# Row numbers become byte offsets on VectorE, and SyncE fetches twenty tiles of a graph layer in place of four

## The chip, the cores and the metric

The kernel runs on one core of one Trainium2 chip. The metric is the device time of one execution in microseconds (us). Engines are named as the profile names them: PE (TensorE), DVE (VectorE), ACT (ScalarE), POOL (GpSimd) and SP (SyncE); SPq and ACTq are the queues of SP and ACT.

## The reference

One layer of a graph network over 50,000 nodes (160 features each) and 50,000 edges, sorted by destination, and a layer norm over the result. Cut to what matters:

```python
h = silu(edge_attr_8 @ fc_w1 / sqrt(8));  weight = h @ fc_w2 / 8          # per edge, 192
f_s, f_v = fctp(x_s, x_v, node_vec1, lin1_w0, lin1_w1)                    # per node
gs, gv = f_s[src], f_v[src]                                              # rows fetched by source
feat = concat(m0a, m0b, m1a, m1b)                                        # products of gs, gv, edge_attr_4, weight
mid = segment_sum(feat, dst, 50000) / 4                                  # added up by destination
conv = fctp(mid, lin2_w0, lin2_w1);  angle = 0.1 * (mid_s @ lin3_w) / sqrt(96) * node_vec1
sc = fctp(x, sc_w0, sc_w1)
out = layernorm(x + cos(angle) * sc + sin(angle) * conv)
```

## The kernel before

The edges stand in 392 tiles of 128 (391 of them hold edges), two tiles make a pair, and there are 196 pairs. The **edge stage** goes over the pairs. For each, the rows of x of its 256 sources are brought into one of X_RING = 48 slots of `x_sb`, 161 floats (node_vec1 and x) in each partition. PE transposes them (L533), multiplies by the weights (L512 to L528), DVE forms the products (L809 to L822), PE transposes and multiplies them (L492 to L505), and a matrix of equal destinations adds up rows of one destination (`combine`, L475 and L479). ACT copies each combined tile into `comb_sb` (L606), and a scatter adds it to rows of `acc` in DRAM. PE works on several pairs at a time: the combine of pair e comes in the turn after the transposes of pair e + 4. The **node stage** then goes over 98 groups of 4 x 128 nodes: it loads x and acc (SP, L306, L291, L313), multiplies, turns, normalizes and stores.

Rows of x come in three ways. `gather` (L366) is an indirect DMA of POOL, 128 rows at once, with the row numbers in `src_sb`. ACT fetches five even tiles, ACT_FETCHED, row by row: between its copies of a pair it issues twice two single-row DMAs, and for 16 rows at a time it loads the row numbers from `act_rows_sb` in SBUF into registers (`fetch_rows`, L628 and L632). SP fetches the tiles of FETCHED, which are 150, 221, 292 and 363: `fetch` (L260 to L273) loads 16 row numbers at a time from DRAM (L267) and issues a DMA for each row (L272). Even tiles are read from `xa`, odd ones from `x_odd`, whose columns stand in another order.

POOL's order is written out by hand (L384 to L397): the first 120 gathers of its own tiles, then for every pair of scatters as many gathers as spread the others evenly up to the last ten pairs; the scatters of the last pairs stand alone. A gather into a slot waits for the transposes (xt_ready) and the product q (q_done) of the pair 48 before; a scatter waits for ACT's copy (comb_copied) and for the scatter before it on its semaphore to land.

SP's order is: src_sb, the constants, 50 DMAs of zeros into acc (L256), a wait for the zeros, the four fetches, three loads of x_last, fourteen loads of x for the first node groups as their place in the ring becomes free (`ring_free`, L280), a wait for all scatters (L328), then the loads and stores of the node stage. PE and DVE wait for a pair's rows in `wait_gathered` (L98), on the semaphores of all three ways.

Of the kernel before, what the change touches and what calls it, by code (L numbers as in the profile page):

```python
# [6 lines left out]
P = 128  # L7
NS, NV, MU = 64, 96, 32
ROW = NS + NV
ROWA = ROW + 1  # L10
# [3 lines left out]
G = 4  # L14
# [12 lines left out]
LOADED = 3  # L27
STAGED = 4
Y_RING = 18
FETCHED = (150, 221, 292, 363)  # L30
LOAD_REGS = 16
ROWS_A_PAIR = 4
ACT_PAIRS = P // ROWS_A_PAIR
# [23 lines left out]


def gnn_program(nc, edge_tiles, xa, x_odd, x_last, src, src_rows, act_rows, dst, dst_rows, ea4, ea8t, constants, acc, out):
    fp32, i32, u16 = mybir.dt.float32, mybir.dt.int32, mybir.dt.uint16  # L60
    ALU, ACT = mybir.AluOpType, mybir.ActivationFunctionType
    NT = dst.shape[1]
    NPAIR = NT // 2
# [34 lines left out]
    def wait_gathered(eng, pair):  # L98

        eng.wait_ge(gathered[pair % GATHER_SEMS], gathered_up_to(pair))  # L100
        for i, n in enumerate(FETCHED):
            if n // 2 == pair:
                eng.wait_ge(fetched[i % 2], (i // 2 + 1) * P * 16)
# [12 lines left out]
    with ExitStack() as ctx:  # L116
        def sb(name, shape, dt=fp32):
            return ctx.enter_context(nc.sbuf_tensor(name, shape, dt))
# [99 lines left out]
        fetched = [sem(f"fetched{s}") for s in range(2)]  # L218
# [29 lines left out]
        @block.sync  # L248
        def _(sp):

            sp.dma_start(src_sb[:, :], src).then_inc(src_in, 16)
            sp.dma_start(constants_sb[:, :], constants).then_inc(consts, 16)
            sp.wait_ge(zeroed_tile, 1)
            for c in range(ZEROS):
                wait(sp, acc_zeroed[c % ZEROING], c // ZEROING * 16)
                sp.dma_start(acc_z[c, :, :], zeros[:, :]).then_inc(acc_zeroed[c % ZEROING], 16)  # L256
            for z in range(ZEROING):
                sp.wait_ge(acc_zeroed[z], 16 * len(range(z, ZEROS, ZEROING)))

            def fetch(i):  # L260

                n = FETCHED[i]
                g, j = n // 2, n % 2
                sp.wait_ge(xt_ready, g - X_RING + 1)
                sp.wait_ge(q_done, g - X_RING + 1)
                for first in range(0, P, LOAD_REGS):
                    rows = nc.values_load_multi_w_load_instructions(  # L267
                        src_rows[i:i + 1, first:first + LOAD_REGS], engines=[mybir.EngineType.SP],
                        min_val=0, max_val=NODES - 1, skip_runtime_bounds_check_because="an edge's source is a node of the graph")[1]
                    for r, row in enumerate(rows):  # L270
                        p = first + r
# [3 lines left out]
            for i in range(len(FETCHED)):  # L275
                fetch(i)

            def ring_free(columns):

                pairs = min(NPAIR, NPAIR - X_RING + -(-columns // (2 * ROWA)))  # L280
                sp.wait_ge(xt_ready, pairs)
                sp.wait_ge(q_done, pairs)

            def load_x_last(b):
                g, count = BATCHES[b]
                if b < LOADED:
                    ring_free((b + 1) * BATCH * G * (ROW - P))
                else:
                    over, groups = BATCHES[b - LOADED]
                    sp.wait_ge(xnt_ready, over + groups)  # L290
                sp.dma_start(xl_sb[:, b % LOADED, 0:count * P], batch_rows(x_last, b).rearrange("p j c -> p (j c)")  # L291
                             ).then_inc(xl_in[b % LOADED], 16)

            def load_x(b):
                g, count = BATCHES[b]
                if b < LOADED:
                    for i in range(count):
                        ring_free(XL_COLUMNS + (b * BATCH + i + 1) * G * ROWA)
                        sp.dma_start(xn_sb[:, b, i * G:(i + 1) * G, :], batch_rows(xa, b)[:, i * G:(i + 1) * G, :]
                                     ).then_inc(xn_in[b], 16)  # L300
                else:
                    over, groups = BATCHES[b - LOADED]
                    sp.wait_ge(x_added, over + groups)
                    sp.wait_ge(xnt_ready, over + groups)
                    sp.wait_ge(triga_done, b - LOADED + 1)
                    sp.dma_start(xn_sb[:, b % LOADED, 0:count * G, :], batch_rows(xa, b)).then_inc(xn_in[b % LOADED], 16)  # L306
# [16 lines left out]
            for b in range(LOADED):  # L323
                load_x_last(b)
            for b in range(LOADED):
                load_x(b)
# [253 lines left out]
        def _(act):  # L580
# [31 lines left out]
            def fetch_rows(k, half):  # L612
# [6 lines left out]
                first = at * ROWS_A_PAIR + half * (ROWS_A_PAIR // 2)  # L619
                if first == 0:  # L620
                    if i == 0:
                        act.wait_ge(act_rows_in, 16)
                    if g >= X_RING:
                        act.wait_ge(xt_ready, g - X_RING + 1)
                        act.wait_ge(q_done, g - X_RING + 1)
                if first % LOAD_REGS == 0:
                    q = first // LOAD_REGS
                    row_regs[:] = nc.values_load_multi_w_load_instructions(  # L628
                        act_rows_sb[q:q + 1, i, :], engines=[mybir.EngineType.Activation],
                        min_val=0, max_val=NODES - 1, skip_runtime_bounds_check_because="an edge's source is a node of the graph")[1]  # L630
# [385 lines left out]
def layouts(x, src, dst, edge_attr_4, edge_attr_8, node_vec1, sc_w0, sc_w1, lin1_w0, lin1_w1, fc_w1,  # L1016
# [47 lines left out]
    def two_tiles(w):  # L1064
# [24 lines left out]

        "x_last": np.ascontiguousarray(xa[:, 1 + P:]),  # L1090
        "src": src_p,
        "src_rows": np.ascontiguousarray(src_p.T[list(FETCHED)]),
# [30 lines left out]
```

## Time and profile before

| | |
|---|---|
| median of 3 runs | 1553.07 us (1552.19 to 1554.31) |
| profiled execution, its own time | 1553.59 us |
| its span | 1551.3 us |
| mean granted clock of PE | 0.929 of full speed |
| busy: PE, PE's weight loads, DVE, ACT, POOL | 1265.1, 1104.0, 931.4, 810.1, 1278.1 us |
| moved by DMA | 220.81 MB, 142 GB/s on average |

The profile is of one execution. Its span runs from the first instruction to the last, and 2.3 us lie around it. Busy time counts neither waits nor the issue of DMAs on SP and ACT, nor register instructions; those of the indirect DMAs on POOL are counted. An idle time stands before the instruction that ended it, with what released it; "issue" is time in which the engine waited for nothing that the profile shows. Line numbers are those of the kernel before.

### The profile page before, as it was taken

How to read it: one execution, taken by the hardware profiler on the slowest of the kernel's cores; microseconds unless marked ns; L12 is line 12 of the kernel's file. 1: busy time of each engine (PE TensorE's matmuls, PEld its weight loads, DVE VectorE, ACT ScalarE, POOL GpSimd, SP SyncE). 2: the span in 40 equal slices, each digit the busy share in tenths (PEclk: the TensorE clock that was granted, in tenths of full speed). 3: DMA queues.
4: the chain of work that ended last, by engine and by line, in shares of the span. 5: the costliest groups of instructions: out<-in, count | busy, mean ns of one | idle time of the engine just before them, and what ended most of it. 6: DMA issues, size and time to landing. Idle time of an engine off the chain costs nothing. (4 is left out here: it accounts for less than half of the span.)

```text
span 1551.3 us, 32511 instructions
## 1 busy us (share of the span) xinstructions
PE 1265.1 (82%) x8524; PEld 1104.0 (71%) x8524; DVE 931.4 (60%) x4681; ACT 810.1 (52%) x1877; POOL 1278.1 (82%) x1043
## 2 busy tenths in 40 slices
PE   6889999999999999987787677777767719988885
PEld 5778888888888888876676566666656717777774
DVE  3556666666666666664445344444443508999998
ACT  3455555555555555553344333343333404988896
POOL 7777888888887788888788888888788769999997
PEclk9999999999999999997888788898887859999998
DMA  9993444444444444444444454445544557999984
GB/s 369 387 380 86 69 70 61 67 68 69 68 68 60 66 70 69 68 68 59 60 61 66 62 81 76 58 68 85 76 67 75 85 130 307 391 402 406 406 329 183
DMA packets 118069, 220.81 MB, mean 142 GB/s; under 512 B 18432, under 2 KB 79264, under 8 KB 114560
## 3 DMA queue, kind: packets, MB, share of 16 engines
q0 software_dynamic: 74640, 63.77, 30.4%
q1 hardware_dynamic: 30544, 137.16, 22.7%
q10 hardware_dynamic: 12704, 17.81, 4.1%
q8 instruction: 72, 1.18, 0.3%
q14 instruction: 109, 0.89, 0.2%
HBM read 121.35 MB, written 97.32 MB: 141 GB/s over the span
## 5 line engine op out<-in xcount | busy, mean ns | idle before, releaser
L379 POOL DMA_INDIRECT acc<-shared,row_sb x391 | 624.2, 1596 | 136.7 <-issue 101.2
L798 DVE TENSOR_TENSOR shared<-FPT,shared 128x192 f32<-128x192 f32 x196 | 70.1, 358 | 505.6 <-ACT shared L662 505.6
L606 ACT ACTIVATE shared<-OC,is_last 128x161 f32<-128x161 f32 x392 | 155.3, 396 | 220.0 <-PE OC L479 105.7
L475 PE MATMUL OC<-shared 128*128 128x161 f32 x784 | 197.8, 336 | 58.2 <-ACT shared L606 53.7
L366 POOL DMA_INDIRECT x_shared<-x_odd,src_sb x193 | 195.8, 1014 | 58.8 <-issue 39.6
L366 POOL DMA_INDIRECT x_shared<-xa,src_sb x189 | 190.8, 1009 | 58.1 <-issue 36.6
L533 PE MATMUL XTZ<-constants_sb,x_shared 128*128 128x128 f32 x588 | 117.5, 313 | 138.8 <-DMA x_shared<-x_odd,src_sb 138.7
L492 PE MATMUL OC<-constants_sb,shared 128*128 128x193 f32 x784 | 217.1, 361 | 0.0
L670 ACT COPY shared<-XTZ 128x384 f32<-128x384 f32 x196 | 93.9, 479 | 190.3 <-PE XTZ L533 190.1
L533 PEld LDWEIGHTS XTZ<-constants_sb,x_shared 128*128 128x128 f32 x588 | 66.3, 151 | 165.9 <-DMA x_shared<-x_odd,src_sb 147.4
L479 PE MATMUL OC<-shared 128*128 128x161 f32 x782 | 184.0, 319 | 0.0
L475 PEld LDWEIGHTS OC<-shared 128*128 128x128 f32 x784 | 128.8, 206 | 72.9 <-ACT shared L606 70.1
L770 DVE SCALAR_TENSOR_TENSOR shared<-dstrow_sb,dst_f,constants_sb 128x256 f32<-128x256 uint16 x392 | 173.6, 479 | 0.0
L700 ACT ACTIVATE shared<-shared,shift,rstd_mean 128x160 f32<-128x160 f32 x361 | 158.4, 515 | 17.1 <-DVE shift L943 17.0
L521 PE MATMUL W<-constants_sb,shared 64*128 64x192 f32 x784 | 158.2, 352 | 0.0
L494 PEld LDWEIGHTS OC<-constants_sb,shared 128*128 128x128 f32 x784 | 153.4, 208 | 0.0
L494 PE MATMUL OC<-constants_sb,shared 128*128 128x97 f32 x784 | 151.0, 277 | 0.0
L512 PE MATMUL FPT<-constants_sb,shared 128*128 128x160 f32 x784 | 140.8, 303 | 0.6 <-ACT shared L670 0.6
L479 PEld LDWEIGHTS OC<-shared 128*128 128x128 f32 x782 | 140.1, 207 | 0.0
L492 PEld LDWEIGHTS OC<-constants_sb,shared 128*128 128x128 f32 x784 | 137.6, 211 | 0.1
L648 ACT COPY shared<-OC 128x386 f32<-128x386 f32 x196 | 94.1, 480 | 79.3 <-PE OC L494 75.3
L435 POOL TENSOR_TENSOR shared<-shared,x_shared 128x640 f32<-128x640 f32 x98 | 130.0, 1327 | 0.0
(92 smaller groups left out, 2693.4 us busy)
## 6 DMA issues: line engine op xcount, KB each, us to landing
acc<-xnt_zeros SPq DMA_DIRECT2D x50, 644.0 KB, 6.4
out<-shared SPq DMA_DIRECT2D x97, 320.0 KB, 9.5
shared<-acc SPq DMA_DIRECT2D x13, 2254.0 KB, 15.8
x_shared<-xa SPq DMA_DIRECT2D x12, 2254.0 KB, 10.5
dstrow_sb<-dst_rows ACTq DMA_DIRECT2D x49, 288.0 KB
x_shared<-xa ACTq DMA_DIRECT2D x640, 0.6 KB
acc<-shared,row_sb POOLq DMA_INDIRECT x391, 3.5
x_shared<-x_last SPq DMA_DIRECT2D x13, 448.0 KB, 10.7
```

What stands on the lines that cost most here:

```text
L366: pool.indirect_dma_start(out=x_sb[:, slot, j * ROWA:(j + 1) * ROWA], out_offset=None, in_=(xa, x_odd)[j], in_offset=bass.IndirectOffsetOn ...
L379: pool.indirect_dma_start(out=acc, out_offset=bass.IndirectOffsetOnAxis(ap=row_sb[:, t:t + 1], axis=0), in_=comb_sb[:, k % RING, j, :], in ...
L475: last = nc.tensor.matmul(out_rows, same_sb[:, e % SLOTS, j, 0:P], feat_sb[:, e % SLOTS, j, 0:ROWA], start=True, stop=t == 0)
L479: last = nc.tensor.matmul(out_rows, same_sb[:, b % SLOTS, i, P:2 * P], comb_sb[:, b % RING, i, :], start=False, stop=True)
L492: nc.tensor.matmul(OUT[:, o:o + OUTW], pt_sb[:, d % 2, (2 + j) * P:(3 + j) * P], lin2_b_sb[:, :], start=True, stop=False)
L494: last = nc.tensor.matmul(OUT[:, o + NV:o + OUTW], pt_sb[:, d % 2, j * P:(j + 1) * P], lin2_a_sb[:, :], start=False, stop=True)
L512: nc.tensor.matmul(F[:, j * ROW:(j + 1) * ROW], xt_sb[:, k % 2, j * P:(j + 1) * P], lin1_a_sb[:, :], start=j == 0, stop=False)
L521: last = nc.tensor.matmul(W[:, j, 0:NW], h_sb[j * NS:(j + 1) * NS, k % 2, :], fc_w2_sb[j * NS:(j + 1) * NS, :], start=True, stop=True)
L533: last = nc.tensor.transpose(XT[:, b * P:(b + 1) * P], x_sb[:, x_slot(a), column:column + P], ident_sb[:, :])
L606: nc.scalar.activation(comb_sb[:, e % RING, j, :], COMB[:, j * ROWA:(j + 1) * ROWA], ACT.Copy, scale=is_last[:, t:t + 1]).then_inc(comb_co ...
L700: last = nc.scalar.activation(y[:, j, :], y[:, j, :], ACT.Identity, bias=shift[:, k % STAGED, n:n + 1], scale=rstd_mean[:, k % STAGED, 0, ...
L770: last = nc.vector.scalar_tensor_tensor(same_sb[:, d % SLOTS, j, :], dstrow_sb[:, chunk % ROUNDS, r:r + 2, :].rearrange("p b e -> p (b e)" ...
```

## The change

The host lays the row numbers of SP's tiles out as ACT's are, and SP loads them once into `src_rows_sb` in SBUF, its second DMA. DVE first of all multiplies both tables by 644, the bytes of a row of 161 floats (`rows_scaled`); SP waits for the first table and ACT for both. The row DMAs of both then address x as one long line of bytes, with the register as the offset. FETCHED now has twenty tiles, all odd, of pairs 52, 63, 74, 85, 97, 108, 118, 127, 135, 141, 148, 155, 162, 169, 175, 179, 183, 187, 191 and 194, on ten semaphores. SP does not wait for the zeros any more (POOL still does). The loads of x_last and of x for the first groups are interleaved with the last fetches: x_last behind fetches 15, 16 and 17, and 2, 3 and 9 loads of x behind fetches 17, 18 and 19.

```diff
-FETCHED = (150, 221, 292, 363)
+FETCHED = tuple(2 * pair + 1 for pair in (52, 63, 74, 85, 97, 108, 118, 127, 135, 141, 148, 155, 162, 169, 175, 179, 183, 187, 191, 194))
+FETCH_SEMS = 10
+LAST_AFTER = (15, 16, 17)
+FIRST_X = (0,) * 17 + (2, 3, 9)
...
+    x_bytes = [t.rearrange("n c -> (n c)").rearrange("(o c) -> o c", o=1).bitcast(u8) for t in (xa, x_odd)]
...
+        src_rows_sb = sb("src_rows_sb", [P // LOAD_REGS, len(FETCHED), LOAD_REGS], i32)
...
             sp.dma_start(src_sb[:, :], src).then_inc(src_in, 16)
+            sp.dma_start(src_rows_sb[:, :, :], src_rows).then_inc(rows_in, 16)
             sp.dma_start(constants_sb[:, :], constants).then_inc(consts, 16)
...
-            for z in range(ZEROING):
-                sp.wait_ge(acc_zeroed[z], 16 * len(range(z, ZEROS, ZEROING)))
-
-            def fetch(i):
+
+            def fetch_rows(i, q):
 
                 n = FETCHED[i]
                 g, j = n // 2, n % 2
-                sp.wait_ge(xt_ready, g - X_RING + 1)
-                sp.wait_ge(q_done, g - X_RING + 1)
-                for first in range(0, P, LOAD_REGS):
-                    rows = nc.values_load_multi_w_load_instructions(
-                        src_rows[i:i + 1, first:first + LOAD_REGS], engines=[mybir.EngineType.SP],
...
-                        sp.dma_start(x_sb[p:p + 1, x_slot(g), j * ROWA:(j + 1) * ROWA], (xa, x_odd)[j][bass.ds(row, 1), :]
-                                     ).then_inc(fetched[i % 2], 16)
...
+                rows = nc.values_load_multi_w_load_instructions(
+                    src_rows_sb[q:q + 1, i, :], engines=[mybir.EngineType.SP],
...
+                for r, row in enumerate(rows):
+                    p = q * LOAD_REGS + r
+                    sp.dma_start(x_sb[p:p + 1, x_slot(g), j * ROWA:(j + 1) * ROWA].bitcast(u8),
+                                 x_bytes[j][:, bass.ds(row, 4 * ROWA)]).then_inc(fetched[i % FETCH_SEMS], 16)
...
+            sp.wait_ge(rows_scaled, 1)
+            first_x = 0
+            for i, n in enumerate(FETCHED):
+                if n // 2 >= X_RING:
+                    sp.wait_ge(xt_ready, n // 2 - X_RING + 1)
+                    sp.wait_ge(q_done, n // 2 - X_RING + 1)
+                for q in range(P // LOAD_REGS):
+                    fetch_rows(i, q)
+                if i in LAST_AFTER:
+                    load_x_last(LAST_AFTER.index(i))
+                for g in range(first_x, first_x + FIRST_X[i]):
+                    load_first_x(g)
+                first_x += FIRST_X[i]
...
                     if i == 0:
-                        act.wait_ge(act_rows_in, 16)
+                        act.wait_ge(rows_scaled, 2)
...
                 for p in range(first, first + ROWS_A_PAIR // 2):
-                    act.dma_start(x_sb[p:p + 1, x_slot(g), j * ROWA:(j + 1) * ROWA],
-                                  (xa, x_odd)[j][bass.ds(row_regs[p % LOAD_REGS], 1), :]).then_inc(act_fetched[i % 2], 16)
+                    act.dma_start(x_sb[p:p + 1, x_slot(g), j * ROWA:(j + 1) * ROWA].bitcast(u8),
+                                  x_bytes[j][:, bass.ds(row_regs[p % LOAD_REGS], 4 * ROWA)]).then_inc(act_fetched[i % 2], 16)
...
+            dve.wait_ge(rows_in, 16)
+            nc.vector.tensor_scalar(src_rows_sb[:, :, :], src_rows_sb[:, :, :], 4.0 * ROWA, None, ALU.mult).then_inc(rows_scaled, 1)
+            dve.wait_ge(act_rows_in, 16)
+            nc.vector.tensor_scalar(act_rows_sb[:, :, :], act_rows_sb[:, :, :], 4.0 * ROWA, None, ALU.mult).then_inc(rows_scaled, 1)
             dve.wait_ge(consts, 16)
```

SP, before, inside a fetched tile, at the border of two blocks of 16 rows (ISA is the register instruction that the profile calls FUSED_REGOPS):

```order
L272 ISA
L272 DMA x_shared<-xa 1x161
L267 TENSOR_LOAD src_rows_ptr
L267 REGISTER_ALU
L267 TENSOR_LOAD src_rows
L272 ISA
L272 DMA x_shared<-xa 1x161
```

SP with the change (its own line numbers), from the zeroing on, and the piece from the end of fetch 17 to the start of fetch 18:

```order
L266 DMA acc<-xnt_zeros 128x1288 x50
L272 TENSOR_LOAD src_rows_sb
L277 DMA x_shared<-x_odd 1x644 x16
```

```order
L277 DMA x_shared<-x_odd 1x644 x16
L293 DMA x_shared<-x_last 128x896
L307 DMA x_shared<-xa 128x644 x2
L272 TENSOR_LOAD src_rows_sb
```

Of a row, only its DMA is left; of a block's border, one load; and loads of x now stand between fetches.

POOL, before, its last gathers (L366) and scatters (L379):

```order
L379 DMA acc<-shared,row_sb 51200x161 x2
L366 DMA x_shared<-xa,src_sb 128x161
L366 DMA x_shared<-x_odd,src_sb 128x161
L379 DMA acc<-shared,row_sb 51200x161 x2
L366 DMA x_shared<-xa,src_sb 128x161
L379 DMA acc<-shared,row_sb 51200x161 x2
L366 DMA x_shared<-x_odd,src_sb 128x161
L366 DMA x_shared<-xa,src_sb 128x161
L379 DMA acc<-shared,row_sb 51200x161 x21
```

POOL with the change, the same place (gathers are L379 there, scatters L392):

```order
L392 DMA acc<-shared,row_sb 51200x161 x2
L379 DMA x_shared<-xa,src_sb 128x161
L392 DMA acc<-shared,row_sb 51200x161 x2
L379 DMA x_shared<-x_odd,src_sb 128x161
L392 DMA acc<-shared,row_sb 51200x161 x2
L379 DMA x_shared<-xa,src_sb 128x161 x2
L392 DMA acc<-shared,row_sb 51200x161 x21
```

Some gathers between the scatters are gone, here that of the odd tile of pair 194; the 21 scatters at the end stand as before.

## Rows read from the trace of the kernel before

**Rows 1.** The page: busy us and instructions of each engine; POOL's slices.

```profile
PE 1265.1 (82%) x8524; PEld 1104.0 (71%) x8524; DVE 931.4 (60%) x4681; ACT 810.1 (52%) x1877; POOL 1278.1 (82%) x1043
...
POOL 7777888888887788888788888888788769999997
```

**Rows 2.** The page's groups: count | busy us, mean ns | idle before, releaser.

```profile
L379 POOL DMA_INDIRECT acc<-shared,row_sb x391 | 624.2, 1596 | 136.7 <-issue 101.2
...
L366 POOL DMA_INDIRECT x_shared<-x_odd,src_sb x193 | 195.8, 1014 | 58.8 <-issue 39.6
L366 POOL DMA_INDIRECT x_shared<-xa,src_sb x189 | 190.8, 1009 | 58.1 <-issue 36.6
```

**Rows 3.** Windows: PE, PEld, DVE, ACT, POOL, clock, DMA share, GB/s.

```profile
200.00:600.00 400.00, 374.06 (x2652) 327.92 (x2651) 260.29 (x1362) 227.93 (x531) 323.91 (x237) 1.00 0.46 67
600.00:1200.00 600.00, 452.85 (x2843) 403.93 (x2842) 284.29 (x1474) 245.82 (x569) 486.08 (x358) 0.87 0.47 69
```

**Rows 4.** PE's waits, 650 to 1230 us: us in total, times, longest.

```profile
PE XTZ L533 <- DMA x_shared<-x_odd,src_sb: 138.7, 42, 5.7
```

**Rows 5.** Groups of POOL's instructions, 160 to 1268 us.

```profile
L379 POOL DMA_INDIRECT acc<-shared,row_sb x390 | 622.5, 1596 | 136.4 <-issue 100.9 <-DMA acc<-shared,row_sb 18.7 <-ACT shared L606 11.3
L366 POOL DMA_INDIRECT x_shared<-x_odd,src_sb x132 | 136.9, 1037 | 40.2 <-issue 21.0 <-DMA acc<-shared,row_sb 15.9 <-ACT shared L606 3.0
L366 POOL DMA_INDIRECT x_shared<-xa,src_sb x129 | 133.4, 1034 | 39.3 <-issue 18.9 <-DMA acc<-shared,row_sb 15.3 <-ACT shared L606 3.7
```

**Rows 6.** Timeline of POOL, end of the edge stage: start us, us.

```profile
1244.58 1.55 POOL L379 DMA_INDIRECT acc<-shared,row_sb  x1 [0.74 <-ACT shared L606]
...
1265.95 1.55 POOL L379 DMA_INDIRECT acc<-shared,row_sb  x1 [0.79 <-DMA acc<-shared,row_sb]
```

**Rows 7.** Timeline of PE, the transposes of pair 194.

```profile
1220.76 0.90 PE L533 MATMUL XTZ<-constants_sb,x_shared 128*128 128x128 f32 x3 [5.29 <-DMA x_shared<-x_odd,src_sb]
```

**Rows 8.** Timeline of SP's queue: zeroing of acc, first fetched tile.

```profile
1.95 109.38 SPq L256 DMA_DIRECT2D acc<-xnt_zeros  x50
168.68 75.29 SPq L272 DMA_DIRECT2D x_shared<-xa  x128
```

**Rows 9.** L272 on SP, 353 to 359 us: ns min/median/max, first and last start.

```profile
L272 SPq DMA_DIRECT2D x_shared<-x_odd x15: 224/225/225, 352.9 to 358.6; - x15
L272 SPq FUSED_REGOPS  x14: 37/37/37, 353.2 to 358.5; - x14
L272 SPq MOVE x_shared<-x_odd x14: 29/29/29, 353.3 to 358.6; - x14
```

**Rows 10.** Instructions of L267 on SP, the whole span.

```profile
L267 SPq TENSOR_LOAD <-src_rows_ptr x32: 846/1112/1500, 165.6 to 813.6; - x32
L267 SPq TENSOR_LOAD <-src_rows x32: 1667/1810/2384, 166.4 to 814.8; - x32
L267 SPq ALU_OP  x31: 42/45/53, 176.8 to 814.7; - x31
```

**Rows 11.** Instructions of L628 on ScalarE's queue, the whole span.

```profile
L628 ACTq TENSOR_LOAD <-act_rows_sb x40: 1191/1199/2590, 23.6 to 937.3; - x40
```

**Rows 12.** DMA issues of the trace: count, KB each, median us to landing.

```profile
shared<-ea8t ACTq DMA_DIRECT2D x49, 32.0 KB, 2.1
```

**Rows 13.** L379 in four windows, with a fetch on SP, without, with, without.

```profile
352.00:428.00 76.00, 42.78 (x27) 1.00 0.47 69
428.00:542.00 114.00, 63.49 (x40) 1.00 0.44 64
542.00:618.00 76.00, 41.80 (x26) 1.00 0.48 70
618.00:747.00 129.00, 71.87 (x45) 0.92 0.44 64
```

**Rows 14.** Groups of DVE's instructions, 0 to 20 us.

```profile
L737 DVE TENSOR_SCALAR constants_sb<-constants_sb 96x160 f32<-96x160 f32 (+6 forms) x9 | 1.8, 244 | 9.2 <-DMA constants_sb<-constants 9.2
```

**Rows 15.** Instructions of L606 on ScalarE, the whole span.

```profile
L606 ACT ACTIVATE shared<-OC,is_last x392: 395/396/399, 34.3 to 1243.9; 128x161 f32<-128x161 f32 x196
```

More of the change, by code:

```diff
@@ L59, in gnn_program @@
 def gnn_program(nc, edge_tiles, xa, x_odd, x_last, src, src_rows, act_rows, dst, dst_rows, ea4, ea8t, constants, acc, out):
-    fp32, i32, u16 = mybir.dt.float32, mybir.dt.int32, mybir.dt.uint16
+    fp32, i32, u16, u8 = mybir.dt.float32, mybir.dt.int32, mybir.dt.uint16, mybir.dt.uint8
     ALU, ACT = mybir.AluOpType, mybir.ActivationFunctionType
@@ L102, in wait_gathered @@
             if n // 2 == pair:
-                eng.wait_ge(fetched[i % 2], (i // 2 + 1) * P * 16)
+                eng.wait_ge(fetched[i % FETCH_SEMS], (i // FETCH_SEMS + 1) * P * 16)
         for i, n in enumerate(ACT_FETCHED):
@@ L217, in gnn_program @@
         gathered = [sem(f"gathered{s}") for s in range(GATHER_SEMS)]
-        fetched = [sem(f"fetched{s}") for s in range(2)]
+        fetched = [sem(f"fetched{s}") for s in range(FETCH_SEMS)]
+        rows_in = sem("rows_in")
+        rows_scaled = sem("rows_scaled")
         act_fetched = [sem(f"act_fetched{s}") for s in range(2)]
@@ L251, in _, with zero @@
             sp.dma_start(src_sb[:, :], src).then_inc(src_in, 16)
+            sp.dma_start(src_rows_sb[:, :, :], src_rows).then_inc(rows_in, 16)
             sp.dma_start(constants_sb[:, :], constants).then_inc(consts, 16)
             sp.wait_ge(zeroed_tile, 1)
-            for c in range(ZEROS):
+            def zero(c):
                 wait(sp, acc_zeroed[c % ZEROING], c // ZEROING * 16)
                 sp.dma_start(acc_z[c, :, :], zeros[:, :]).then_inc(acc_zeroed[c % ZEROING], 16)
-            for z in range(ZEROING):
-                sp.wait_ge(acc_zeroed[z], 16 * len(range(z, ZEROS, ZEROING)))
-            def fetch(i):
+            def fetch_rows(i, q):
                 n = FETCHED[i]
                 g, j = n // 2, n % 2
-                sp.wait_ge(xt_ready, g - X_RING + 1)
-                sp.wait_ge(q_done, g - X_RING + 1)
-                for first in range(0, P, LOAD_REGS):
-                    rows = nc.values_load_multi_w_load_instructions(
-                        src_rows[i:i + 1, first:first + LOAD_REGS], engines=[mybir.EngineType.SP],
-                        min_val=0, max_val=NODES - 1, skip_runtime_bounds_check_because="an edge's source is a node of the graph")[1]
-                    for r, row in enumerate(rows):
-                        p = first + r
-                        sp.dma_start(x_sb[p:p + 1, x_slot(g), j * ROWA:(j + 1) * ROWA], (xa, x_odd)[j][bass.ds(row, 1), :]
-                                     ).then_inc(fetched[i % 2], 16)
-            for i in range(len(FETCHED)):
-                fetch(i)
+                rows = nc.values_load_multi_w_load_instructions(
+                    src_rows_sb[q:q + 1, i, :], engines=[mybir.EngineType.SP],
+                    min_val=0, max_val=(NODES - 1) * 4 * ROWA, skip_runtime_bounds_check_because="an edge's source is a node of the graph")[1]
+                for r, row in enumerate(rows):
+                    p = q * LOAD_REGS + r
+                    sp.dma_start(x_sb[p:p + 1, x_slot(g), j * ROWA:(j + 1) * ROWA].bitcast(u8),
+                                 x_bytes[j][:, bass.ds(row, 4 * ROWA)]).then_inc(fetched[i % FETCH_SEMS], 16)
             def ring_free(columns):
@@ L295, in load_x, with load_first_x @@
                 g, count = BATCHES[b]
[L296 to L306, printed above, removed]
+                over, groups = BATCHES[b - LOADED]
+                sp.wait_ge(x_added, over + groups)
+                sp.wait_ge(xnt_ready, over + groups)
+                sp.wait_ge(triga_done, b - LOADED + 1)
+                sp.dma_start(xn_sb[:, b % LOADED, 0:count * G, :], batch_rows(xa, b)).then_inc(xn_in[b % LOADED], 16)
+            def load_first_x(g):
+                b, i = LOAD_OF[g]
+                ring_free(XL_COLUMNS + (b * BATCH + i + 1) * G * ROWA)
+                sp.dma_start(xn_sb[:, b, i * G:(i + 1) * G, :], batch_rows(xa, b)[:, i * G:(i + 1) * G, :]
+                             ).then_inc(xn_in[b], 16)
             def load_acc(b):
@@ L321, in store @@
                 sp.dma_start(group_rows(out, s), y_sb[:, s % Y_RING, :, :]).then_inc(stored[s % Y_RING], 16)
[L323 to L326, printed above, removed]
+            for c in range(ZEROS):
+                zero(c)
+            sp.wait_ge(rows_scaled, 1)
[11 more added lines that the diff above has]
+                first_x += FIRST_X[i]
             for j in range(2):
@@ L629, in fetch_rows @@
                         act_rows_sb[q:q + 1, i, :], engines=[mybir.EngineType.Activation],
-                        min_val=0, max_val=NODES - 1, skip_runtime_bounds_check_because="an edge's source is a node of the graph")[1]
+                        min_val=0, max_val=(NODES - 1) * 4 * ROWA, skip_runtime_bounds_check_because="an edge's source is a node of the graph")[1]
                 for p in range(first, first + ROWS_A_PAIR // 2):
-                    act.dma_start(x_sb[p:p + 1, x_slot(g), j * ROWA:(j + 1) * ROWA],
-                                  (xa, x_odd)[j][bass.ds(row_regs[p % LOAD_REGS], 1), :]).then_inc(act_fetched[i % 2], 16)
+                    act.dma_start(x_sb[p:p + 1, x_slot(g), j * ROWA:(j + 1) * ROWA].bitcast(u8),
+                                  x_bytes[j][:, bass.ds(row_regs[p % LOAD_REGS], 4 * ROWA)]).then_inc(act_fetched[i % 2], 16)
             CHUNKS = NPAIR // CHUNK
@@ L1091, in layouts @@
         "src": src_p,
-        "src_rows": np.ascontiguousarray(src_p.T[list(FETCHED)]),
+        "src_rows": np.ascontiguousarray(src_p.T[list(FETCHED)].reshape(len(FETCHED), P // LOAD_REGS, LOAD_REGS).transpose(1, 0, 2)),
         "act_rows": np.ascontiguousarray(src_p.T[list(ACT_FETCHED)].reshape(len(ACT_FETCHED), P // LOAD_REGS, LOAD_REGS).transpose(1, 0, 2)),
```

## The prediction

> **What bounds the kernel now.** I read the page's busy shares first: in [rows 1] PE and POOL are both busy for 82% of the span, so the average does not decide between them. The slices do: POOL stands at 7 or 8 tenths in every slice up to the end of the edge stage, without a break. Next the costliest groups [rows 2]. POOL's queue holds 382 gathers of rows of x (L366) and 391 scatters into acc (L379). Busy and idle time together they make 386.6 + 116.9 + 624.2 + 136.7 = 1264 us, and the last scatter starts at 1266 us [rows 6]. So POOL issues from the start of the program to the end of the edge stage, and most of the idle time before each is "issue", in which it waits for nothing that the profile shows. Third the windows [rows 3]: from 200 to 600 us PE is busy for 94% at a granted clock of 1.00, from 600 to 1200 us for 75% at 0.87. Fourth PE's waits [rows 4]: between 650 and 1230 us it waits 138.7 us, in 42 pieces, for gathered rows. PE lives on the 60 pairs gathered beforehand, catches up, and then follows POOL. The edge stage lasts as long as POOL's queue. The node stage begins with loads of acc that need every scatter, so it starts when that queue is empty and keeps its length.
>
> **What the change takes from POOL.** FETCHED grows from 4 to 20 tiles, so POOL issues 16 gathers fewer, 366; the scatters stay. All 16 fall behind POOL's first 120 gathers, which stay 120. There a gather costs, with the idle time before it, (136.9 + 40.2 + 133.4 + 39.3) / 261 = 1.340 us [rows 5]. 16 x 1.340 = **21.4 us less**. The tail of the stage, 21 scatters in a row in both orders, does not shrink: ten steps take 1265.95 - 1244.58 us, 2.1 apiece [rows 6].
>
> What is late next? PE's transposes of pair 194 start at 1220.8 us [rows 7], and the scatters that need them, those of pair 190, at 1244.6 us [rows 6]; less 2 to 3 us for the combine and its copy that leaves about 21 us of slack. And PE can follow a faster POOL: its waits of 138.7 us shrink first. DVE and ACT are busy for 284 and 246 of 600 us [rows 3].
>
> The Trainium skill speaks against such a move: "DMA: Bandwidth & Descriptors", section "Issuing engines are not separate DMA queues", holds that the DMAs of all engines run on the same 16 DMA engines, and that another issuing engine saves only the sequencer's time of issue, usually small beside the DMA. By it the sum would stay near 1553. The trace agrees with the first half only: issue time is just what is scarce here, and the DMA engines' share is 0.46 to 0.47 [rows 3].
>
> **What it puts on SP.** SP issues 20 x 128 = 2560 single-row DMAs in place of 512. If SP is late with a tile, PE waits, then the scatters, then everything. So the cost of a tile on SP decides.
> - Before, a tile takes 75.3 us [rows 8]. Inside a block of 16 rows the step is (358.6 - 352.9) / 14 = 0.407 us: a DMA of 0.225, FUSED_REGOPS 0.037, MOVE 0.029 [rows 9], and 0.116 in three gaps of 0.039. Between blocks stand a load of the pointer, 1.112, an ALU_OP, 0.045, and a load of 16 registers from DRAM, 1.810 [rows 10], with three gaps 3.08 us. 127 x 0.407 + 0.225 + 7 x 3.08 = 73.5; the other 1.8 us of the 75.3 are not explained by these, and I keep them.
> - Afterwards the order shows no ISA row between the DMAs: FUSED_REGOPS and one gap go, 0.407 - 0.076 = 0.331. MOVE never has a row in the order; I keep it. The load reads SBUF. SP has no such row before. ScalarE has it, 16 registers from SBUF in 1.199 us [rows 11]; SP's own load from DRAM, 1.810, is the other end. I take ScalarE's, the same instruction, source and count. With its gap 1.24.
> - 128 x 0.331 + 8 x 1.24 + 1.8 = **54.1 us a tile**. Bounds: 53 (the 1.8 shrinks with the number of instructions) and 59 (the DRAM load's price).
>
> SP begins when the zeroing of acc is issued, 1.95 + 109.38 = 111.3 us [rows 8]. No ring slot is waited for: a tile needs the pair 48 before its own, and SP's tiles start later than that throughout. 111.3 + 20 x 54.1 + 3 for the loads of x in between = 1196, and 2.5 us to land (a small transfer takes 2.1 [rows 12]) make 1199. PE would reach pair 194 at 1220.8 - 21.4 = 1199.4, and with the slack nothing shifts until 1220. In terms of a tile: above (1220 - 2.5 - 3 - 111.3) / 20 = **55.2 us** each further microsecond costs 20.
>
> **The rest.**
> - Contention: SP's rows are in flight for 20 x 54 - 4 x 75 = 780 us more. In the two windows with a fetch POOL starts 53 scatters in 152 us, in the two without 85 in 243 us [rows 13]: 0.3% apart. That is 0 to 2.4 us; I take **1**.
> - ScalarE's 640 row DMAs lose FUSED_REGOPS too, 640 x 0.076 = 49 us of its queue in all. It is not the bound: nothing.
> - VectorE multiplies two small tiles and first waits for two more loads. It waited 9.2 us for the constants anyway, and such an operation takes 0.24 us [rows 14]. The bounds are 0 and some microseconds of a later start of PE. Cover: ScalarE has combined rows from 34 us on [rows 15], and POOL's scatters begin only behind 120 gathers, over 100 us later. If that cover were gone, the few microseconds would show in full.
> - SP loads nine groups of x behind its last tile; like before, they wait for PE's last transposes and are due at the node stage: hidden.
>
> **Sum.** The profiled execution took 1553.6 us (span 1551.3 and 2.3 around it). 1553.6 - 21.4 + 1 = 1533.2; the median of the runs shown is 0.5 lower, so **1532.7 us**.
>
> **Rivals.**
> 1. SP is late, and the kernel gets slower. One mechanism: the load of 16 registers on SP costs from SBUF what it costs from DRAM. At 59 us a tile the last one lands at 111.3 + 1180 + 5.5 = 1297, 77 us after 1220: 1533 + 77 = 1610. It costs from 55.2 us a tile on and turns the sign at 56.3. For it: no row of SP shows this load, and the margin is 2% of a tile, 4% to the sign. Against it: ScalarE's rows, and the 1.8 us that I charged in full. If the step kept its 0.407 a tile would take 64 us and the kernel about 1710. Chance 0.14. A rule that speaks for this rival stands in the Trainium skill, "Runtime: NRT & Kernel Launch", section "Instruction fetch mechanics": a register load costs about 200 ns a register, an estimate of 3.2 us for 16, some 70 us a tile and over 1800 us. The trace does not agree: 1.2 and 1.8 us for 16 registers.
> 2. SP is a little late, between 55.2 and 56.1 us a tile: the gain is partly eaten, 1537 to 1550. Chance 0.08.
> 3. The gain is hidden: the landing of scatters takes over, since a pair with one gather leaves only one pause between scatters on the same semaphore. For it: in the tail, without gathers, the landing already sets the pace. Against it: over the whole stage, tail included, landed scatters account for 18.7 us of the idle time before L379 [rows 5]. 1553, chance 0.04.
>
> **Chances and range.** The forecast, 1528 to 1537, has 0.74. A measurement of this kernel can tell about 0.2%, 3.1 us. Faster by over 0.2%: forecast and most of rival 2, 0.81. Within: rival 3 and the edge of 2, 0.05. Slower: rival 1, 0.14. The range reaches from 1528 (no contention, and scatters a little quicker with fewer gathers) over rival 2 to 1551; rival 1 and a little on each side are left out.
>
> **What would show it.** In the changed kernel: 366 gathers and 391 scatters on POOL, the last scatter at about 1245 us; steps of 0.33 us between SP's row DMAs, its register load at 1.2 us, a tile at 53 to 54 us; SP's last tile ending by 1200; the stretch from the last scatter to the end as long as before, 285 us. Wrong would be: a load on SP of 1.8 us or steps of 0.4; SP's last tile ending after 1220, waits of PE in the last pairs for a tile that SP fetched, and gaps between POOL's scatters behind them. A mean of L379 above 1596 ns would show contention.

## The result, and the profile after

The changed kernel takes **1540.72 us** (median of 4 runs, 1535.59 to 1544.20), the kernel before on the same chip 1553.69 (4 runs, 1552.19 to 1558.36). The ratio is 0.9913 [0.9895, 0.9932]: faster by 13 us where 20.4 were forecast (1532.7 from 1553.07). A second session (f1_again, below) gave 0.9908 [0.9885, 0.9932], 14.5 us. The profiled execution took 1542.51 us, its span is 1540.3; that of before, 1553.6 and 1551.3, is 11.0 longer.

The page of the changed kernel, POOL's three groups (count | busy us, mean ns | idle before, releaser). They answer to [rows 2]; gathers are L379 now, scatters L392:

```profile
L392 POOL DMA_INDIRECT acc<-shared,row_sb x391 | 624.1, 1596 | 143.1 <-issue 105.4
...
L379 POOL DMA_INDIRECT x_shared<-xa,src_sb x191 | 195.9, 1025 | 59.1 <-issue 35.7
...
L379 POOL DMA_INDIRECT x_shared<-x_odd,src_sb x175 | 177.2, 1013 | 53.4 <-issue 36.6
```

Busy and idle time of one engine fill its time without a rest, so they can be subtracted term by term. The sum must come out; what it tells is where the difference lies:

| POOL, us | before | after | difference | forecast |
|---|---|---|---|---|
| gathers, busy | 386.6 | 373.1 | -13.5 | -16.6 |
| idle before gathers | 116.9 | 112.5 | -4.4 | -4.9 |
| scatters, busy | 624.2 | 624.1 | -0.1 | +1 |
| idle before scatters | 136.7 | 143.1 | **+6.4** | 0 |
| sum | | | -11.6 | -20.4 |

The start of the last scatter moved just as much, from 1265.95 [rows 6] to 1254.31 (about 1245 was forecast). From its end to the end of the span are 284.4 us, before 283.8. So the node stage kept its length, and what is missing of the gain lies in the edge stage, in the idle time before scatters, and 3.1 us in longer gathers (xa: 1025 ns, before 1009; in f1_again 1012, so this part is no property of the change).

What released the scatters: waits of POOL, changed kernel, 160 to 1256 us (us in total, times, longest us):

```profile
POOL acc L392 <- issue: 105.4, 332, 0.7
...
POOL acc L392 <- DMA acc<-shared,row_sb: 23.0, 21, 2.7
POOL acc L392 <- ACT shared L619: 9.8, 22, 0.9
```

For landed scatters it was 18.7 us before, in [rows 5]. The names are rough here: ACT's copy of a tile was finished at least 19 us before its scatter wherever one waited, in this trace and in that of before, so the waits put down to ACT were not for ACT. How such a wait looks, from POOL's timeline (start us, us, then idle before in brackets), first a piece with one gather between two pairs of scatters, then one with two, and last some scatters of the tail:

```profile
1178.49 1.57 POOL L392 DMA_INDIRECT acc<-shared,row_sb  x1 [0.31 <-issue]
1180.37 1.56 POOL L392 DMA_INDIRECT acc<-shared,row_sb  x1 [0.30 <-issue]
1182.24 1.32 POOL L379 DMA_INDIRECT x_shared<-xa,src_sb  x1 [0.30 <-issue]
1186.29 1.57 POOL L392 DMA_INDIRECT acc<-shared,row_sb  x1 [2.73 <-DMA acc<-shared,row_sb]
1188.17 1.56 POOL L392 DMA_INDIRECT acc<-shared,row_sb  x1 [0.30 <-issue]
1190.04 1.02 POOL L379 DMA_INDIRECT x_shared<-xa,src_sb  x1 [0.30 <-ACT shared L619]
1191.36 0.98 POOL L379 DMA_INDIRECT x_shared<-x_odd,src_sb  x1 [0.30 <-issue]
1192.65 1.62 POOL L392 DMA_INDIRECT acc<-shared,row_sb  x1 [0.30 <-issue]
...
1231.15 1.55 POOL L392 DMA_INDIRECT acc<-shared,row_sb  x1 [0.69 <-ACT shared L619]
1233.16 1.55 POOL L392 DMA_INDIRECT acc<-shared,row_sb  x1 [0.46 <-issue]
...
1254.31 1.55 POOL L392 DMA_INDIRECT acc<-shared,row_sb  x1 [0.49 <-issue]
```

A scatter waits until the one two before it has landed, since the two share a semaphore. Two unhindered steps of 1.87 us are 3.7 us from start to start; a gather between them adds 1.35, two add 2.65. So the two starts lie 3.7, 5.1 or 6.4 us apart. Not all of this is room: by the semaphore's updates in the traces, the scatters that waited started 0.73 us or more after the landing that they waited for (the median is 0.76). That leaves a landing 3.0, 4.3 or 5.6 us. In the tail, without gathers, landings take 3.4 to 3.5 us, more than 3.0, so every step is 2.1 instead of 1.87 us, as before: (3.45 + 0.76) / 2 = 2.1. The scatter at 1186.29 waited 2.73 us behind a single gather, for one that took 6.4 us to land; behind two gathers it would have waited 1.4. Sixteen places between two pairs of scatters lost the second of their two gathers, so the places with one gather grew from 109 to 125, and those with two fell from 76 to 60. The part of the idle times before scatters that lies above the usual 0.30 us (summed over the timeline, tail of 21 scatters apart) is 9.8 us before, 17.1 after and 14.8 in f1_again; the tail has 7.9, 7.0 and 7.0. The longest of these waits stands at the same place in both traces of the changed kernel, before the scatter at 1186.29 here and in f1_again at 1181.30, 2.75 us.

SP. Its timeline in the changed kernel (as [rows 8]), one block of L277 (as [rows 9]) and its register loads over the whole span (as [rows 10], ns min/median/max):

```profile
2.02 111.73 SPq L266 DMA_DIRECT2D acc<-xnt_zeros  x50
116.43 8.66 SPq L277 DMA_DIRECT2D x_shared<-x_odd  x21
...
1125.90 51.57 SPq L277 DMA_DIRECT2D x_shared<-x_odd  x128
1177.57 42.55 SPq L307 DMA_DIRECT2D x_shared<-xa  x9
```

```profile
L277 SPq DMA_DIRECT2D x_shared<-x_odd x16: 227/228/298, 1125.9 to 1130.8; - x16
L277 SPq MOVE x_shared<-x_odd x15: 29/29/29, 1126.2 to 1130.8; - x15
```

```profile
L272 SPq TENSOR_LOAD <-src_rows_sb x160: 1132/1240/2460, 113.9 to 1171.1; - x160
```

FUSED_REGOPS is gone, a step is (1130.8 - 1125.9) / 15 = 0.33 us, the load takes 1.24. From 116.4 to 1177.5 us SP fetched 20 tiles, 53.1 us each with all that lies between. PE reaches pair 194 at 1211.2 us, 34 us after SP's last row. No wait of PE for a tile of SP stands in its list: neither under a name nor as "issue", which is how h1 below shows such a wait. The first line of the list (650 to 1225 us) is still that for POOL's gathers, 138.7 us in [rows 4]:

```profile
PE XTZ L546 <- DMA x_shared<-x_odd,src_sb: 135.0, 41, 5.9
```

### The profile page after: what moved, and what is told of

It is laid out like the page before. It is cut to its first block and busy times, and to the rows that moved or that the text cites. A ratio compares the mean times of both kernels' runs of the same rounds, so it can differ in the third digit from the quotient of the medians.

```text
span 1540.3 us, 35538 instructions
## 1 busy us (share of the span) xinstructions
PE 1262.0 (82%) x8524; PEld 1102.5 (72%) x8524; DVE 931.1 (60%) x4683; ACT 812.8 (53%) x1877; POOL 1264.5 (82%) x1027
## 5 line engine op out<-in xcount | busy, mean ns | idle before, releaser
L392 POOL DMA_INDIRECT acc<-shared,row_sb x391 | 624.1, 1596 | 143.1 <-issue 105.4
L379 POOL DMA_INDIRECT x_shared<-xa,src_sb x191 | 195.9, 1025 | 59.1 <-issue 35.7
L546 PE MATMUL XTZ<-constants_sb,x_shared 128*128 128x128 f32 x588 | 117.1, 312 | 136.7 <-DMA x_shared<-x_odd,src_sb 135.0
L379 POOL DMA_INDIRECT x_shared<-x_odd,src_sb x175 | 177.2, 1013 | 53.4 <-issue 36.6
```

Source lines behind the costliest of these rows:

```text
L379: pool.indirect_dma_start(out=x_sb[:, slot, j * ROWA:(j + 1) * ROWA], out_offset=None, in_=(xa, x_odd)[j], in_offset=bass.IndirectOffsetOn ...
L392: pool.indirect_dma_start(out=acc, out_offset=bass.IndirectOffsetOnAxis(ap=row_sb[:, t:t + 1], axis=0), in_=comb_sb[:, k % RING, j, :], in ...
L546: last = nc.tensor.transpose(XT[:, b * P:(b + 1) * P], x_sb[:, x_slot(a), column:column + P], ident_sb[:, :])
```

## The experiments

Twelve runs in three sessions. The kernel before ran in each: median 1550.11 (17 runs), 1551.38 (11) and 1555.44 (11). Ratios are to those, with 95% intervals in brackets; absolute medians of different sessions differ by some us.

What was open: where 6 to 8 us of the gain went. Two theories said that landed scatters hold POOL back: the **traffic** of 2560 row transfers makes scatters land later, or **fewer gathers** leave less room between scatters of one semaphore. A third said that the new **form** (byte offsets, the loads and products ahead) costs something by itself. All edits are to the changed kernel unless another is named.

**e1_form_only**: the new form with the old four tiles.

```diff
-FETCHED = tuple(2 * pair + 1 for pair in (52, 63, 74, ...
+FETCHED = (150, 221, 292, 363)
```

> The new form (register load from SBUF, byte offsets, loads of x behind the fetches) with the old four tiles on SP; POOL keeps its 382 gathers. All theories: no change that can be measured, ratio 0.998 to 1.002, since SP and ScalarE are not what bounds. A tile on SP takes 53 us in place of 75. If the form itself costs (VectorE's start, byte rows), the ratio is over 1.002.

1553.27 us, 1.0018 [1.0008, 1.0028]: +2.8 us by the ratio, at the upper edge of what was expected. The profiled execution does not show where: idle time before scatters 134.6, gathers 387.3 busy. These 134.6 us are 2.1 under before with the same order of gathers and scatters, so this much two traces can differ. Of the form one thing is visible, a first gather at 4.63 us.

**e2_traffic_only**: e1, and SP also fetches the 16 new tiles, into a scratch tile, while POOL gathers them as before.

```diff
+GHOSTS = tuple(n for i, n in enumerate(FETCHED) if i not in (2, 7, 12, 17))
+OWN_FETCHED = tuple(n for n in FETCHED if n not in GHOSTS)
...
+                    to = scratch[p:p + 1, i % 2, :] if n in GHOSTS else x_sb[p:p + 1, x_slot(g), j * ROWA:(j + 1) * ROWA]
```

> SP issues all 2560 rows as in the changed kernel, but the rows of 16 of the tiles go to a scratch tile, and POOL gathers those 16 itself: 382 gathers as before. Theory T (SP's traffic delays the landing of scatters, and POOL waits for them): 7 to 10 us slower than before, about 1561, idle time before scatters from landed scatters well above the 18.7 us of before. Rival F (a pair with one gather has too little between its scatters): within 2 us of before, since the gathers are all there. Both could share it: then 3 to 6.

1556.84 us, 1.0037 [1.0024, 1.0050]: 5.7 us over before, less than theory T's 7 to 10, and the transfers alone cost 2.9 us over e1 by the ratios, 3.6 by the medians. Idle time before scatters rises from 134.6 to 136.4, about half of it; the stretch from the last scatter to the end is 285.5 us, in e1 283.2. The scatters' lines of the two pages, e1 first:

```profile
L396 POOL DMA_INDIRECT acc<-shared,row_sb x391 | 624.0, 1596 | 134.6 <-issue 105.8
```

```profile
L400 POOL DMA_INDIRECT acc<-shared,row_sb x391 | 624.5, 1597 | 136.4 <-issue 107.2
```

**e3_left_out**: the 16 tiles are fetched by nobody, and their pairs compute with rows that an earlier pair left in the slot.

```diff
-                for q in range(P // LOAD_REGS):
+                for q in range(P // LOAD_REGS if n not in GHOSTS else 0):
```

> 16 of the twenty tiles are fetched by nobody (these tiles compute with old rows), so POOL issues 366 gathers and SP only 512 rows. Theory T: the full 20 to 21 us, about 1532. Rival F: the gain of the changed kernel, 12 to 13 us, about 1541. Excess idle before scatters outside the tail: T 9 to 10 us as before, F 16 to 17.

1537.51 us (1531.84 to 1538.50), 0.9903 [0.9886, 0.9919]: 12.6 us under before. Without one row transfer of the new tiles the gain still isn't 21: theory T's 1532 is missed, and the gain is the 12 to 13 us that rival F (fewer gathers) had written. Idle time before scatters:

```profile
L393 POOL DMA_INDIRECT acc<-shared,row_sb x391 | 624.8, 1598 | 139.3 <-issue 107.6
```

That is 2.6 us over before and 4.7 over e1, which has the same form. What exceeds 0.30 us outside the tail is 13.2, against 9.8 before and 8.4 in e1; F had said 16 to 17 and T 9 to 10. So fewer gathers alone bring part of the waits. By the times they bring nearly all: with the traffic the ratio is 0.9913 and 0.9908, without it 0.9903, and these intervals do not tell them apart. Whether traffic brings another part is not shown.

**e4_four_sems**: the changed kernel with four semaphores for scatters in place of two, so that a scatter waits for the one four before. The rows that are not the last of their destination go to four spare blocks in place of two, since four scatters may now be in flight.

```diff
-                if k > 0:
-                    pool.wait_ge(scattered[j], 16 * k)
+                if t >= 4:
+                    pool.wait_ge(scattered[t % 4], 16 * (t // 4))
...
-                ).then_inc(scattered[j], 16)
+                ).then_inc(scattered[t % 4], 16)
...
-            pool.iota(spare_row[:, :], pattern=[[0, NPAIR], [P, 2]], base=NODES, channel_multiplier=1).then_inc(prep, 1)
+            pool.iota(spare_row[:, :], pattern=[[0, NPAIR // 2], [P, 4]], base=NODES, channel_multiplier=1).then_inc(prep, 1)
```

> The changed kernel with the scatters on four semaphores in place of two, each with its own spare rows, so that a scatter waits for the one four before it and not two. T and F agree that the lost 8 us are waits for landed scatters: the waits outside the tail go (about 10 us) and the tail's with them (5 to 7), 1520 to 1530. If the lost time is something else (slower gathers, PE late), no change against the changed kernel: 1540.

1516.68 us (1516.18 to 1516.86), **0.9782** [0.9769, 0.9795], 21 us under e3 and below the 1520 to 1530 expected. Page and waits (160 us to the end) of this kernel:

```profile
L392 POOL DMA_INDIRECT acc<-shared,row_sb x391 | 623.6, 1595 | 119.3 <-issue 102.2
```

```profile
POOL acc L392 <- issue: 102.2, 335, 0.3
...
POOL acc L392 <- ACT shared L619: 7.0, 23, 0.3
...
POOL acc L392 <- DMA acc<-shared,row_sb: 5.5, 18, 0.3
```

119.3 us over 391 scatters is 0.305 each. No wait is longer than 0.3 us, in the tail neither: what is named as releaser there came while the engine was busy anyway. This says that all of the excess was landed scatters, provided that the spare blocks, which the edit changes too, did not make them land sooner. They did not: by the updates of the semaphores, 38 of the first 370 scatters took over 4.3 us to land here, 39 before, and the median is 3.5 us in both. Nor does traffic move these figures: 39 in e2 with it, 39 in e3 without. What the change itself is worth this run does not say yet. For that the kernel before needs the same edit.

**f1_again**: the changed kernel once more, beside the next three.

> The changed kernel itself, beside the others of this call: ratio 0.989 to 0.993 to before, as in its first timing.

1536.88 us, 0.9908 [0.9885, 0.9932]. Its page shows 140.7 us of idle time before scatters, after's 143.1, before's 136.7: +4.0 to +6.4 (over e1's 134.6 it is +6.1 to +8.5). Its scatters on the page, and its longest wait on POOL's timeline:

```profile
L392 POOL DMA_INDIRECT acc<-shared,row_sb x391 | 624.2, 1597 | 140.7 <-issue 108.0
```

```profile
1181.30 1.57 POOL L392 DMA_INDIRECT acc<-shared,row_sb  x1 [2.75 <-issue]
```

**f2_before_four**: the kernel before with the edit of e4.

> The kernel before with the scatters on four semaphores. Its profile has 9.5 us of excess idle before scatters outside the tail and 7.8 in the tail; if these are waits for landed scatters they all go: 17 us, ratio 0.989. Then the change with four semaphores (ratio 0.978) is worth 17 to 18 us over this one, near the 16 gathers at 1.30 to 1.34 us less the cost of its form.

1536.81 us, 0.9906 [0.9882, 0.9930], 14.6 us where 17 were expected. The edit alone is worth as much to the old kernel as the whole change. Its page, scatters:

```profile
L379 POOL DMA_INDIRECT acc<-shared,row_sb x391 | 624.4, 1597 | 119.1 <-issue 103.0
```

Idle time before scatters is now equal with and without the change, 119.1 and 119.3, where it was 136.7 and 143.1 with two semaphores.

**f3_form_four** and **f4_traffic_four**: e1 and e2 with the edit of e4.

> Four semaphores, four tiles on SP, the new form. The form alone cost a ratio of 1.0018 with two semaphores. If that cost lies in the start of POOL (first gather 0.3 to 0.7 us later) or anywhere but in the landing waits, it shows here too: 1 to 3 us over f2. If it was the chance of waits for landings, f3 equals f2 within 1 us.

> Four semaphores, the new form, and the 16 tiles both gathered by POOL and fetched by SP into a scratch tile. Theory T (traffic costs by delaying landings that POOL waits for): equal to f3 within 1 us, since nothing waits for a landing any more. Rival T2 (traffic slows POOL's own instructions or the node stage): 3 us over f3, as e2 was over e1.

1537.09 us, 0.9909 [0.9886, 0.9933], and 1538.06, 0.9910 [0.9886, 0.9934]. With nothing left that waits for landings, the medians put the form at 0.3 and the traffic at 1.0 us, with two semaphores at 3.2 and 3.6. The intervals here are over 3 us wide to each side, so that the costs shrink is likely and not shown.

**i1_four_again**: e4 once more, in the third session.

> The changed kernel with four semaphores once more, beside the next: ratio 0.977 to 0.980 to before.

1517.32 us, 0.9757 [0.9738, 0.9776]. So with four semaphores the change is worth 0.9782 / 0.9906 = 0.9875, 19.2 us, with e4, and 0.9850, 23.1 us, with i1; by the medians 20.1 and 19.5. The intervals leave each of these some 4 us to either side. With two semaphores it was worth 13 and 14.5. The last scatter ends at 1229.4 us (e4), in f2 at 1251.9: 22.5 us earlier.

The next two undo the change's two parts on SP, to see whether rival 1 was a real danger and at which price.

**h1_row_numbers**: row numbers in place of byte offsets, loads still from SBUF; DVE multiplies this table by 1.

```diff
-                    sp.dma_start(x_sb[p:p + 1, x_slot(g), j * ROWA:(j + 1) * ROWA].bitcast(u8),
-                                 x_bytes[j][:, bass.ds(row, 4 * ROWA)]).then_inc(fetched[i % FETCH_SEMS], 16)
+                    sp.dma_start(x_sb[p:p + 1, x_slot(g), j * ROWA:(j + 1) * ROWA],
+                                 (xa, x_odd)[j][bass.ds(row, 1), :]).then_inc(fetched[i % FETCH_SEMS], 16)
```

> The changed kernel, but SP addresses by row numbers: FUSED_REGOPS is back between its row DMAs (registers still from SBUF). A tile costs 52.9 + 128 x 0.076 = 62.6 us; the last of twenty ends at 116 + 1252 + 3 = 1371, lands 2.5 later, and PE stands for it: 1374 - 1220 = 154 us too late. 1690 us, between 1675 and 1715. If lateness on SP is hidden somewhere, less.

1712.34 us, one run: 22 over what was expected here, and 2 over the "about 1710" of the prediction. From the first row at 111.9 to the last at 1392.5 us a tile took 64.0 us with all between, where 62.6 were expected; that is why SP's last row came 21 us later than the 1371 expected. SP's timeline, the start of PE's pair 194 and of the first scatter behind it:

```profile
1330.16 62.35 SPq L277 DMA_DIRECT2D x_shared<-x_odd  x128
```

```profile
1393.58 0.87 PE L546 MATMUL XTZ<-constants_sb,x_shared 128*128 128x128 f32 x3 [48.84 <-issue]
```

```profile
1396.79 1.55 POOL L392 DMA_INDIRECT acc<-shared,row_sb  x1 [51.22 <-ACT shared L619]
```

This is what a late SP looks like: SP's last row is issued at 1392.5, PE starts 1.1 us later and POOL 4.3 us later. PE's wait stands there as "issue", since no row names the landing of SP's single rows: in such a kernel "issue" of 48.8 us is a wait. In the whole PE has 227.1 us of this kind in 6 waits, and at the profiled clock of 0.883 (after: 0.929). FUSED_REGOPS and its gap, 0.08 us a row, cost 172 us over the changed kernel, since 2560 rows stand one behind the other.

**h2_from_dram**: h1, and the row numbers come from DRAM, so the old form in full with 20 tiles.

```diff
-                    src_rows_sb[q:q + 1, i, :], engines=[mybir.EngineType.SP],
+                    src_rows[q:q + 1, i, :], engines=[mybir.EngineType.SP],
```

> As h1, and the registers are loaded from DRAM with a pointer, the whole old way for twenty tiles: 79 us a tile, last one at 116 + 1580 + 5.5 = 1702, 480 us too late: 2015 us, between 1990 and 2040.

2023.42 us, one run; 2015 was expected. The last tile is issued from 1631.05 to 1706.9 us, 75.84 a tile, and each block's border holds both loads:

```profile
L272 SPq TENSOR_LOAD <-src_rows_ptr x160: 1020/1108/2542, 111.3 to 1697.4; - x160
L272 SPq TENSOR_LOAD <-src_rows x160: 1707/1818/3468, 112.9 to 1698.6; - x160
```

So the move of 16 gathers pays only with both parts of the new form.

**i2_22_tiles**: e4 and two tiles more for SP, the odd ones of pairs 24 and 40, whose 16 blocks of rows stand between the DMAs of zeros.

```diff
             for c in range(ZEROS):
                 zero(c)
+                if c == 0:
+                    sp.wait_ge(rows_scaled, 1)
+                if c % 3 == 2 and blocks:
+                    fetch_rows(*blocks.pop(0))
```

> Four semaphores and 22 tiles: SP fetches the odd tiles of pairs 24 and 40 too, in 16 blocks between the DMAs of zeros, where it waits 94 us anyway. POOL issues 364 gathers. If SP stays in time, 2 x 1.30 = 2.6 us less than i1, ratio 0.976. If the blocks hold the zeroing up beyond POOL's first scatter at 157 us, or crowd the DMA engines that are full there, the gain is lost or turned round.

1563.37 us, 1.0054 [1.0035, 1.0072]: 46 us slower than i1, where two gathers fewer are 2.6. SP's timeline, its register loads from 20 to 60 us, and POOL's two long waits:

```profile
25.44 1.76 SPq L267 DMA_DIRECT2D acc<-xnt_zeros  x3
31.23 5.18 SPq L278 DMA_DIRECT2D x_shared<-x_odd  x16
36.47 1.90 SPq L267 DMA_DIRECT2D acc<-xnt_zeros  x3
42.49 5.16 SPq L278 DMA_DIRECT2D x_shared<-x_odd  x16
...
188.23 846.38 SPq L278 DMA_DIRECT2D x_shared<-x_odd  x2048
...
1198.98 51.46 SPq L278 DMA_DIRECT2D x_shared<-x_odd  x128
```

```profile
L273 SPq TENSOR_LOAD <-src_rows_sb x3: 3638/3903/3991, 27.2 to 50.3; - x3
```

```profile
190.03 0.94 POOL L384 DMA_INDIRECT x_shared<-xa,src_sb  x1 [32.10 <-DMA acc<-xnt_zeros]
...
1254.79 1.56 POOL L397 DMA_INDIRECT acc<-shared,row_sb  x1 [17.32 <-issue]
```

Three zeros and a block of rows take 11.3 us (31.23 to 42.49) where three zeros alone took 3 x 2.23. Over 16 blocks that is 73 us, and the zeroing ends at about 186 in place of 114. POOL waits 31.8 us more for the zeros, and once more at the end: SP's last tile is issued until 1250.4, the scatter behind it starts 4.35 us later, after 17.3 us of waiting. 31.8 + 17.0 is 49 us, less the two gathers 46. SP had no free time there after all; its margin is read from the last tile, not from gaps between zeros.

## Why the prediction came out as it did

The direction and the bottleneck were right, the size was not. The measured 1540.72 us lies outside the 1528 to 1537 that the forecast itself claimed, and inside the stated range only because that reached on over rival 2 to 1551. Rival 2, an SP that is a little late, did not happen. That its band holds the measured time is luck; the cause was that of rival 3, in part.

- **What bounds the kernel**: right. The last scatter moved by 11.6 us and the span by 11.0, and the node stage kept its length (284.4, 283.8; 283.2 to 285.5 in the traces of e1 to f4 and i1).
- **16 gathers x 1.340**: the price was a little high. The gathers removed stood second between two pairs of scatters. Over the timeline of before, the 76 such gathers took 0.996 us, with 0.305 of idle time before each, 1.30 in place of 1.340: 20.8 us in place of 21.4. With four semaphores the last scatter moves by 22.5 us from f2 and by 21.3 from f3, and the time by 19 to 23: this is what the step is worth where nothing eats it. The Trainium skill's rule that another issuing engine saves only the time of issue, "usually small relative to the DMA itself" ("DMA: Bandwidth & Descriptors", "Issuing engines are not separate DMA queues"), holds in its first half: it is time of issue that was saved, but on POOL that was 1.30 us a gather, and it set the end.
- **SP**: right, with room. The step 0.33 as said, the load 1.24 (1.20 said), 53.1 us a tile with all between (54.1 said); the 1.8 us charged in full were not needed. SP began at 116.4 rather than 111.3, since zeroing ended at 113.75 and the first load took longest. The last tile ended at 1177.5 in place of 1196. Of the 1.8 us that the working of the old tile left over, a part has a row now: about once in 128 instructions of SP's queue a pause of 0.33 us stands in place of 0.04, three times a tile before and twice in the changed kernel, some 0.3 us each time; its cause stays open. h1 shows that the term was worth its working: at a step of 0.41 the sign turns, and the price written for it, about 1710, was met within 3 us. The Trainium skill's rule of about 200 ns a register ("Runtime: NRT & Kernel Launch", "Instruction fetch mechanics") would be, as an estimate, 3.2 us for a load of 16; the trace does not agree, 1.24 us.
- **Contention, 1 us**: the transfers themselves stretch no scatter, the mean of L379 was 1596 and that of L392 is 1596. But the bound came from [rows 13], 53 scatters beside SP's rows in the old order. Waits for landings are a few single events of 1 to 3 us, which so short stretches can't price. By the medians e2 shows 3.6 us over e1 with two semaphores, f4 1.0 over f3 with four.
- **The step that failed** is rival 3, taken as all or nothing. Its mechanism was stated rightly, "a pair with one gather leaves only one pause between scatters on the same semaphore", and then dismissed by the 18.7 us of [rows 5]. That sum says what landings cost in the old order; it was no bound for an order with less room. It should have been a term: 16 places, and two landings over each, that get 4.3 us in place of 5.6, times what landings overrun the one but not the other. In the trace of before, 39 of the first 370 landings take over 4.3 us and one over 5.6, and the overrun is 0.058 us a landing on average: an estimate of 32 x 0.058 = 1.9 us. The measured term is +4.0 to +6.4 us of idle time before scatters. Of it e3 (fewer gathers alone) shows 2.6 over before and 4.7 over e1, and e2 (traffic alone, over e1) 1.8. These come from one trace each, and e1 with the old order lies 2.1 under before, so neither the split nor the rest above 1.9 is settled; that the whole vanishes with four semaphores is shown.
- **ACT and DVE parts, nothing**: e1 says 2.8 us by its times, f3 0.3, with over 3 us of uncertainty. No row was found that holds the difference, and it stays open.

The sum made anew, from the two traces themselves, so that it must nearly close: 1553.6 - 20.8 + 6.4 (waits for landings) + 2.9 (longer gathers in this execution) + 0.6 (node stage) = 1542.7, measured 1542.5.

## What to carry to other kernels

When a queue bounds the kernel and work is taken from it, ask what that work was covering: here each gather was also 1.3 us of room for a scatter to land, and a fifth to a third of its price came back as waiting. Before or with such a move, deepen what the remaining work waits for (here a second pair of semaphores and spare blocks); it was worth 14.6 us by itself and 20 with the change, and both together reach 1516.7 us, 0.978 of before. The name that a profile gives to the end of a wait is worth a second look: the same wait stands once as a landed scatter and once as "issue". Where thousands of small instructions stand in one queue, an instruction of 37 ns and a gap of the same size in each decide over the sign.

## What was not expected of the hardware

- The load that gives a queue its next addresses is cheap alone and dear behind other work: 16 registers from SBUF take 1.24 us, but 3.6 to 4.0 us where it stands between DMAs of zeros that the same engine issued just before (i2), and 2.46 at the end of the zeroing in the changed kernel. Why is not shown.
- The landing of an indirect scatter is 3.5 us at the median of the page of before, but single ones take far longer: by its semaphore's updates, the scatter that started at 1178.49 us landed 6.4 us later, and the one that waited for it started at 1186.29, 7.8 us after it. Two in flight don't cover this; in the kernels with four no wait above 0.32 us is left before a scatter of the first 370.
- Which scatters land late repeats. In the two traces of the changed kernel the landing times of the same scatters go together (a correlation of 0.69 over the first 370), in the two of e4 less (0.41), in different kernels hardly (0.37 or less). So a part of these waits belongs to the order of the kernel and is no chance; what makes them late stays open.
